# Gated delta net in chunks: new stage orders on every engine, key and query products of the scan apart, beta in masks and keys, outputs gated in one pass

### What is the reference?

```python
def step(S, inp):                       # one token; S is [b, head, 64, 128]
    qt, kt, vt, bt, gt = inp
    S = S * jnp.exp(gt)[..., None, None]
    kv = jnp.einsum('bhk,bhkv->bhv', kt, S)
    delta = (vt - kv) * bt[..., None]
    S = S + jnp.einsum('bhk,bhv->bhkv', kt, delta)
    ot = jnp.einsum('bhk,bhkv->bhv', qt, S)
    return (S, ot)
...
q = _l2norm(q) * SCALE                  # q, k, v: projection, causal conv of 4 taps, silu
k = _l2norm(k)
_, os_ = jax.lax.scan(step, S0, (qs, ks_, vs, bs, gs))     # 512 tokens, 12 heads
...
var = jnp.mean(o * o, axis=-1, keepdims=True)
o = o * jax.lax.rsqrt(var + 1e-05) * g_norm_weight
o = o * g * jax.nn.sigmoid(g)           # g = hidden_states @ Wg
return o.reshape(b, l, VD) @ Wo
```

### What does the change do?

The common list of stages is replaced by one list for each engine. The key products with the state (`key_part`) are issued ahead of the next mask's products, the product with the inverse (`unknowns`) ahead of the query products (`query_part`) for chunks 0 and 1. On DVE the differences `rb` come right behind the solve (chunk 0: with the key sums between), and `scale` of the chunk before comes behind them; `rms(1)` comes ahead of `levels(2)`. The factor beta leaves the eviction of the unknowns, which becomes one copy for each group of four heads; it is multiplied into the keys' decay factor (`dec`), and into the masks: for chunks 2 and 3 into the decay mask `dt` on POOL, ahead of `gram`, whose own pass on POOL goes; for chunks 0 and 1 into `pt` by one more pass on POOL. The outputs of chunks 0 to 2 are scaled and gated by 12 DVE instructions of 128x128 in place of one DVE pass and one POOL pass of 128x1536.

```diff
-        ksq, qsq = dl_a[:, 0:HW // 2], dl_a[:, HW // 2:HW]
+
+        def squares(c):
+            a = dl_a if c < 2 else qse_a
+            return a[:, 0:HW // 2], a[:, HW // 2:HW]
+
...
         def k_banks(c):
-            return few_banks if c == 1 else PS[6:8]
+            return [PS[6:8], few_banks, PS[2:4], PS[2:4]][c]
...
-        stages = []
-        for c in range(NT):
-            if c:
-                stages.append(("gate", c - 1))
-            stages.append(("levels", c))
-            if c == 0:
-                stages += [("values", 1), ("scale_v", 0)]
-            if c + 1 == NT:
-                stages += [("enter_stats", 1), ("rms", c - 1), ("enter_norm", 1), ("enter_h", 1), ("gate", c)]
-            elif c:
-                stages.append(("rms", c - 1))
-            if c + 1 < NT:
-                stages.append(("subst", c + 1))
-            if c:
-                stages.append(("scale", c - 1))
-            if c + 1 == NT:
-                stages += [("enter_q", 1), ("enter_k", 1), ("enter_qkv", 1)]
-            if c + 2 < NT:
-                stages += [(name, c + 2) for name in ("keys", "queries", "key_scale", "query_scale", "mask")]
-            stages.append(("scan", c))
-            if c == 0:
-                stages.append(("scale_v", 1))
-            if c + 1 == NT:
-                stages.append(("square", c))
-            if c:
-                stages.append(("project", c - 1))
-            if c + 2 < NT:
-                stages += [("gram", c + 2), ("attend", c + 2), ("scale_v", c + 2)]
-        stages += [("rms", NT - 1), ("scale", NT - 1), ("project", NT - 1)]
...
-                     + [("conv", 3), ("values", 0), ("gram", 1), ("attend", 1), ("conv", 4)] + stages)
-        for c in range(NT):
-            pe_stages.insert(pe_stages.index(("project", c)), ("turn_out", c))
-        pe_stages.insert(pe_stages.index(("gram", 2)), ("gate_first", 0))
-        for c in range(1, NT):
-            pe_stages.insert(pe_stages.index(("gate", c)), ("gate_first", c))
-        pe_stages.remove(("gram", 3))
-        pe_stages.insert(pe_stages.index(("project", 0)), ("gram", 3))
-        pe_stages.remove(("gate_first", 2))
-        pe_stages.insert(pe_stages.index(("project", 1)), ("gate_first", 2))
-        act_stages = [("conv", 0)] + first + [("conv", 1)] + second + [("conv", 2), ("conv", 3)] + stages
-        dve_stages = [("conv", 0)] + first + [("conv", 1)] + second[:2] + [("subst", 0)] + second[2:] + [("conv", 2), ("gram", 1), ("attend", 1)] + stages
-        dve_stages.remove(("gram", 3))
-        dve_stages.insert(dve_stages.index(("project", 0)), ("gram", 3))
+                     + [("conv", 3), ("values", 0), ("gram", 1), ("attend", 1), ("conv", 4)])
+        pe_stages += [("levels", 0), ("values", 1), ("keys", 2), ("queries", 2), ("key_part", 0), ("mask", 2), ("unknowns", 0), ("query_part", 0),
+                      ("outputs", 0), ("gate_first", 0), ("gram", 2), ("attend", 2), ("gate", 0)]
+        pe_stages += [("levels", 1), ("keys", 3), ("queries", 3), ("key_part", 1), ("mask", 3), ("unknowns", 1), ("query_part", 1),
+                      ("outputs", 1), ("turn_out", 0), ("gram", 3), ("project", 0), ("attend", 3), ("gate_first", 1), ("gate", 1)]
+        pe_stages += [("levels", 2), ("key_part", 2), ("query_part", 2), ("unknowns", 2),
+                      ("outputs", 2), ("turn_out", 1), ("gate_first", 2), ("project", 1), ("gate", 2)]
+        pe_stages += [("levels", 3), ("enter_norm", 1), ("gate_first", 3), ("gate", 3), ("enter_qkv", 1),
+                      ("key_part", 3), ("query_part", 3), ("unknowns", 3), ("outputs", 3),
+                      ("turn_out", 2), ("project", 2), ("turn_out", 3), ("project", 3)]
+        act_stages = [("conv", 0)] + first + [("conv", 1)] + second + [("conv", 2), ("conv", 3)]
+        act_stages += [("levels", 0), ("values", 1), ("keys", 2), ("queries", 2), ("mask", 2),
+                       ("unknowns", 0), ("key_scale", 2), ("query_scale", 2), ("query_part", 0)]
+        act_stages += [("gate", 0), ("levels", 1), ("rms", 0), ("keys", 3), ("queries", 3), ("mask", 3),
+                       ("unknowns", 1), ("key_scale", 3), ("query_scale", 3), ("query_part", 1), ("project", 0)]
+        act_stages += [("gate", 1), ("rms", 1), ("levels", 2), ("query_part", 2), ("unknowns", 2), ("project", 1)]
+        act_stages += [("gate", 2), ("levels", 3), ("enter_stats", 1), ("rms", 2), ("enter_norm", 1), ("enter_h", 1), ("gate", 3),
+                       ("enter_q", 1), ("enter_k", 1), ("enter_qkv", 1), ("query_part", 3), ("unknowns", 3),
+                       ("square", 3), ("project", 2), ("rms", 3), ("scale", 3), ("project", 3)]
+        dve_stages = [("conv", 0)] + first + [("conv", 1)] + second[:2] + [("subst", 0)] + second[2:] + [("conv", 2), ("gram", 1), ("attend", 1)]
+        dve_stages += [("levels", 0), ("subst", 1), ("keys", 2), ("differences", 0), ("queries", 2), ("key_scale", 2),
+                       ("outputs", 0), ("gram", 2), ("attend", 2)]
+        dve_stages += [("levels", 1), ("rms", 0), ("subst", 2), ("differences", 1), ("keys", 3), ("queries", 3), ("scale", 0), ("key_scale", 3),
+                       ("outputs", 1), ("gram", 3), ("project", 0), ("attend", 3), ("rms", 1)]
+        dve_stages += [("levels", 2), ("subst", 3), ("differences", 2), ("scale", 1), ("outputs", 2), ("project", 1)]
+        dve_stages += [("levels", 3), ("enter_stats", 1), ("rms", 2), ("enter_norm", 1), ("enter_h", 1), ("scale", 2), ("enter_qkv", 1),
+                       ("differences", 3), ("outputs", 3), ("square", 3), ("project", 2), ("scale", 3), ("project", 3)]
         pool_stages = [("mask", 0), ("conv", 0), ("gram", 0), ("mask", 1), ("conv", 1), ("gram", 1), ("mask", 2)]
-        for name, c in stages:
-            if name != "mask":
-                pool_stages.append((name, c))
-            if name == "gram" and c + 1 < NT:
-                pool_stages.append(("mask", c + 1))
-
+        pool_stages += [("levels", 0), ("scale_v", 0), ("decay_state", 0), ("scale_queries", 0), ("scale_v", 1), ("scale_decays", 2),
+                        ("scale_queries", 1), ("gram", 2), ("mask", 3), ("scale_v", 2), ("rms", 0)]
+        pool_stages += [("decay_state", 1), ("scale_decays", 3), ("rms", 1), ("gram", 3), ("scale_v", 3)]
+        pool_stages += [("decay_state", 2), ("rms", 2), ("enter_q", 1), ("enter_k", 1), ("enter_qkv", 1), ("scale", 3)]
...
+                        elif g == 0:
+                            pe.wait_ge(k_sq, at(b, k_sq, 2 * (c + 1)))
...
                     pe.wait_ge(t_in, at(b, t_in, 16 * 16 * (c + 1)))
-                    pe.wait_ge(bm_ready, at(b, bm_ready, NG * (c + 1)))
+                    if c >= 2:
+                        pe.wait_ge(gd_ready, at(b, gd_ready, NG * (c + 1)))
...
-                def scan(c):
+                def state_products(c, first, done, banks):
 
                     sl = slice(c * P, (c + 1) * P)
+                    for n, (g, j) in enumerate(BY_ROWS):
+                        if n == LOWER_FROM:
+                            pe.wait_ge(lower_ps, lower())
+                        h, rows = key_row(g, j)
+                        last = mm(banks[g][:, j * P:(j + 1) * P], qk_t[rows, first + h // 2, sl], state[rows, h // 2, :], start=True, stop=True)
+                        if n == UPPER_DONE:
+                            last.then_inc(lower_ps, 1)
+                        if n == LAST[g]:
+                            last.then_inc(done, 1)
+
+                def key_part(c):
+
                     pe.wait_ge(s_ready, at(b, s_ready, 2 * c + 1))
                     if c + 1 == NT:
                         pe.wait_ge(h_ready, at(b, h_ready, ENTER[1] + 1))
+                    pe.wait_ge(lv_sb, at(b, lv_sb, L_SB * (c + 1)))
+                    if c == 0:
+                        pe.wait_ge(v_tok, at(b, v_tok, HD))
+                    else:
+                        pe.wait_ge(gate_ready, at(b, gate_ready, NG * (c if c + 1 < NT else NT)))
+                    state_products(c, NP, ks_ps, ks_banks)
+
+                def query_part(c):
+
                     if c + 2 < NT:
-                        pe.wait_ge(k_sq, at(b, k_sq, 2 * (c + 3)))
-                    else:
-                        pe.wait_ge(lv_sb, at(b, lv_sb, L_SB * (c + 1)))
-                        pe.wait_ge(gate_ready, at(b, gate_ready, NG * (c if c + 1 < NT else NT)))
-                    for name, done, banks in (("ks", ks_ps, ks_banks), ("qs", qs_ps, low_banks)):
-                        if name == "qs" and c + 2 < NT:
-                            pe.wait_ge(q_sq, at(b, q_sq, 2 * (c + 3)))
-                            pe.wait_ge(dt_ready, at(b, dt_ready, NG * (c + 3)))
-                        elif name == "qs" and c + 1 == NT:
-                            pe.wait_ge(qk_f, at(b, qk_f, 2, 1))
-                            pe.wait_ge(v_ready, at(b, v_ready, 1, 1))
-                        for n, (g, j) in enumerate(BY_ROWS):
```

(111 more changed lines are left out.)

16 lines of the change are left out of this document (6 added, 10 removed).

### Where does the old version spend its time?

One profiled execution on the slowest core, in us unless ns is written; L12 is line 12 of the kernel. 1 busy time (PEld: TensorE's weight loads), 2 busy tenths in 40 slices (PEclk: granted clock), 3 DMA queues, 4 the chain that ended last, 5 costly groups with the idle time before them and its releaser, 6 DMA issues.

```text
span 3026.3 us, 67182 instructions
## 1 busy us (share of the span) xinstructions
PE 2553.4 (84%) x24722; PEld 1754.3 (58%) x24722; DVE 1856.5 (61%) x4392; ACT 1577.2 (52%) x3528; POOL 931.5 (31%) x641
## 2 busy tenths in 40 slices
PE   4888889888898888888888888888888888888888
PEld 2546755467554775556645566455764566644675
DVE  4377563775637656576645765467654676646666
ACT  0475534844348554474545744457444674446644
POOL 2044230542206331154302433034330343304422
PEclk8999999989999899999999998999989998999989
DMA  6101030010400113001220003101031011210102
GB/s 217 57 6 18 12 119 30 8 18 10 145 5 10 16 21 134 4 12 17 62 90 4 16 14 93 62 1 17 12 93 62 1 17 17 89 62 4 18 15 91
DMA packets 232972, 128.72 MB, mean 43 GB/s; under 512 B 177884, under 2 KB 220260, under 8 KB 225668
## 3 DMA queue, kind: packets, MB, share of 16 engines
q1 hardware_dynamic: 227792, 118.11, 14.1%
q10 hardware_dynamic: 4836, 6.03, 0.5%
HBM read 86.95 MB, written 37.11 MB: 41 GB/s over the span
## 4 chain that ended last, share of the span: by engine, by line
PE 34%; DVE 19%; issue 17%; ACT 14%; POOL 8%; DMA 5%; SPq 2%; POOLq 0%; ACTq 0%; DVEq 0%
PE bank L692 4%; DVE small L1333 4%; PE bank L899 3%; DVE blk_t L1335 3%; PE bank L683 3%; ACT arena L1599 3%; PE bank L609 3%; PE bank L1009 2%; PE bank L928 2%; DVE mx L1141 2%; ACT vq L1607 2%; DMA vq<-k_rows 2%; PE bank L536 2%; PE bank L498 2%; ACT arena L1600 2%
## 5 line engine op out<-in xcount | busy, mean ns | idle before, releaser
L498 PE MATMUL bank<-mask_k,ident_bf 128*128 128x512 bf16 x1464 | 358.8, 381 | 5.5 <-ACT arena L1674 5.5
L1285 DVE SCALAR_TENSOR_TENSOR arena<-bank,conv,arena 128x510 f32<-128x510 f32 (+1 forms) x384 | 284.1, 747 | 55.9 <-ACT arena L1600 33.4
L1848 POOL TENSOR_TENSOR arena<-arena 128x511 f32<-128x511 f32 x192 | 243.3, 1271 | 180.2 <-DVE arena L1285 179.3
L1856 POOL TENSOR_TENSOR arena<-upto,gk 128x1536 f32<-128x1536 f32 x32 | 88.1, 2753 | 651.3 <-DVE beta L1278 651.3
L758 PE MATMUL bank<-h_t,arena 128*128 128x512 f32 x384 | 211.1, 642 | 56.5 <-DVE arena L1285 56.5
L1141 DVE TENSOR_REDUCE mx<-bank 128x2 f32<-128x768 f32 (+3 forms) x187 | 201.5, 1122 | 61.9 <-PE bank L537 58.8
L498 PEld LDWEIGHTS bank<-mask_k,ident_bf 128*128 128x128 bf16 x1464 | 132.6, 98 | 155.0 <-issue 19.2
L1900 POOL TENSOR_TENSOR arena<-arena,ogt 128x1536 f32<-128x1536 f32 x24 | 82.4, 3434 | 416.7 <-DVE arena L1414 416.7
L1563 ACT ACTIVATE arena<-bank 128x384 f32<-128x384 f32 (+1 forms) x384 | 167.2, 560 | 58.0 <-PE bank L595 57.2
L536 PE MATMUL bank<-vq 128*128 128x512 bf16 (+3 forms) x544 | 131.1, 330 | 59.4 <-issue 31.2
L953 PE MATMUL bank<-state,vq 64*128 64x128 f32 x1536 | 115.6, 305 | 52.9 <-ACT arena L1674 48.2
(11 more groups left out here) (293 smaller groups left out, 6012.9 us busy)
## 6 DMA issues: line engine op xcount, KB each, us to landing
vq<-q_rows SPq DMA_DIRECT2D x18, 1024.0 KB, 7.6
vq<-k_rows SPq DMA_DIRECT2D x18, 1024.0 KB, 10.9
arena<-w_bounce SPq DMA_DIRECT2D x16, 1024.0 KB, 8.0
q_rows<-qkp SPq DMA_DIRECT2D x81, 128.0 KB, 2.4
k_rows<-qkp SPq DMA_DIRECT2D x81, 128.0 KB, 2.4
arena<-in_L_attn_Wv_dram SPq DMA_DIRECT2D x8, 768.0 KB, 11.1
t<-t_bounce SPq DMA_DIRECT2D x256, 12.0 KB, 1.7
x<-t_bounce SPq DMA_DIRECT2D x256, 12.0 KB, 1.8
```

The source lines that it names most:

```text
L498: mm(PS[bank][:, :], ident_bf[:, :], mask_k[:, :, :].rearrange("p h w -> p (h w)"), start=True, stop=True)
L1285: ins = V.scalar_tensor_tensor(a[:, k:T], ps[:, 0:T - k], conv[:, n, 3 - k:4 - k], a[:, k:T], ALU.mult, ALU.add)
L1848: G.tensor_tensor(acc[:, n % 4, 1:T], acc[:, n % 4, 1:T], acc2[:, n % 3, 0:T - 1], ALU.add).then_inc(taps_added, 1)
```

### How long did it take before?

| | before |
|---|---|
| median of 3 runs | 3034.77 us (3030.7 to 3035.86) |
| profiled execution: its time, its span | 3028.05 us, 3026.3 us |
| PE busy | 2553.4 us, 84% |
| DVE busy | 1856.5 us, 61% |
| ACT busy | 1577.2 us, 52% |
| POOL busy | 931.5 us, 31% |
| chain that ended last: PE, DVE, issue, ACT, POOL, DMA | 34%, 19%, 17%, 14%, 8%, 5% |

### What did the forecast say?

PE was taken as busiest in the scan stages, idling on DVE and what DVE holds up on ACT. Savings of 15 us a row, 120 us in all, less 15 us for POOL, gave 2930 us, range 2890 to 2980 us.

### What happened to the run time?

Change in run time: -3.9%.

| | before | after |
|---|---|---|
| median | 3034.82 us, 4 runs | 2913.81 us, 4 runs (2909.32 to 2917.35) |
| ratio, 95% interval | | 0.9609 (0.9591 to 0.9628) |
| profiled execution: time, span | 3028.05 us, 3026.3 us | 2909.32 us, 2907.6 us |

What follows compares the result with a forecast made beforehand.

Steps and rivals of the forecast that it cites:

- Chunk 1, 9 us forecast: Scan of chunk 1: PE's 7.93 us gap goes and some 9 us are saved in each row.
- The cause given for chunk 1: Chunk 1: differences put right behind the solve on DVE, and ACT's masks no longer waiting for the key sums.
- The squares: Chunk 1: POOL loses the 3.42 us pass and gets the squares, for which DVE waits 3.54 us, done earlier.
- Chunk 2, 4 us forecast: Chunk 2: 1.75 us sum, small followers and 1.76 us scaling leave the differences' way; about 4 of 4.82 us gap go.
- Chunk 0, 2 us forecast: Chunk 0: the unknowns are evicted while PE makes query products, saving about 2 us.
- The 15 us taken off for POOL: Whole kernel: 15 us deducted from the 120 us saving for POOL passes that now meet DVE products more often.
- the stretch of chunk 3 and the next row's entry: Chunk 3: covered by the entry of the next row, so nothing counted there.
- The other side, near 3075 us by more POOL passes: Two more POOL passes delay chunk 2's masks and hold DVE products, costing 20 us a row; slower by over 0.2%: 0.05.

### Why was the prediction right, and where it was not?

The forecast was 2930 us, from a sum of 15 us for each of eight batch rows less 15 us in all; measured were 2913.81 us, ratio 0.9609 (0.9591 to 0.9628), that is 14.8 us a row in the trace.

The main cause of the outcome is the new order around the product with the inverse. With the orders of the kernel after and the work of the kernel before the kernel took 2947.18 us, which is 2.76% of the 3.91%. In the batch row that was read it closes PE's waits of 7.93 us in chunk 1, 2.06 us in chunk 0 and all but 0.57 us of the 4.82 us in chunk 2.

**Chunk 1, 9 us forecast.** Measured were 7.96 us in the mean, and the term hides two things. In the two rows where PE kept its full clock the stretch from `levels(1)` to `levels(2)` took 38.6 us, 10.8 us less than before; in the other six it took 40.8 to 43.6 us. A row of that kind, PE's timeline in the merges of `levels(1)` and behind:

```profile
1701.43 0.62 PE L864 MATMUL bank<-arena,bm 64*64 64x64 f32 x7
1703.64 1.65 PE L864 MATMUL bank<-arena,bm 64*64 64x64 f32 x14 [1.59 <-issue]
...
1707.73 2.82 PE L758 MATMUL bank<-ident,vq 128*128 128x128 f32 x12
1710.48 2.75 PE L922 MATMUL bank<-state,vq 64*128 64x128 f32 x24
```

and the stretches around it (length, PE, weight load, DVE, ACT, POOL busy with counts, then granted clock, DMA share, GB/s):

```profile
1697.00:1701.50 4.50, 4.12 (x126) 2.90 (x127) 4.21 (x12) 2.67 (x9) 1.47 (x2) 1.00 0.09 27
1701.50:1707.70 6.20, 4.61 (x49) 4.45 (x48) 5.45 (x23) 1.94 (x5) 0.00 (x0) 0.60 0.00 0
1707.70:1713.10 5.40, 5.40 (x37) 4.98 (x36) 2.54 (x7) 3.29 (x9) 0.00 (x0) 0.52 0.14 39
1713.10:1735.00 21.90, 21.85 (x197) 17.96 (x195) 16.70 (x41) 11.29 (x29) 11.40 (x7) 1.00 0.15 15
```

PE stands 1.59 us in the middle of a group of products for no cause that the profile names ("issue"), the granted clock goes to its lower level, 1.2 GHz, and the transposes take 2.82 us in place of 1.53. Such a stand of about 1 us is there in three rows of the kernel before too, and cost nothing there: PE only came later to its wait and waited 2.7 to 3.9 us in place of 7.9 us, and the stretch took 49.2 to 49.5 us in all eight rows. The kernel before had its low clock behind the wait itself, here in one row of it:

```profile
1403.40:1411.40 8.00, 0.07 (x3) 0.06 (x2) 7.83 (x12) 2.71 (x8) 3.86 (x2) 0.69 0.17 33
1411.40:1414.20 2.80, 2.80 (x24) 2.61 (x24) 2.70 (x11) 0.71 (x3) 0.99 (x1) 0.50 0.29 27
...
1418.90:1433.00 14.10, 14.10 (x138) 12.10 (x138) 7.73 (x13) 4.56 (x10) 6.07 (x5) 1.00 0.05 6
```

That is the kernel before: PE is idle for nearly all of 8.0 us, the granted clock in the 2.8 us behind it is 0.50, and it is back at 1.00 soon after. The Trainium skill, "TensorE: Matmul & The Clock Gate", section "What's actually happening", says that the throttled state is the default and that activity releases it; the two stretches agree, 0.50 behind the idle time and 1.00 after products. How much the clock costs was measured: with products that nobody reads issued in the two gaps of the kernel before, a row gained 0.9 us in chunk 1 where the clock stayed full and 1.9 us in chunk 2, and the kernel as a whole took 3046.13 us (1.0051, 1.0025 to 1.0078); in four of its rows the fill was longer than what was left of the wait. The gap cost by its length and only a little by the clock. Now that PE has no slack in this stretch, a stand and the fall of the clock with it cost 2 to 5 us together, 1.0 to 1.6 us of it the stand.

**The cause given for chunk 1.** The forecast put its gain down to the differences behind the solve on DVE and to ACT's masks, and gave the unknowns ahead of the query products only the 2 us of chunk 0. That step failed. With DVE's order alone undone the kernel took 2980.38 us, 67 us more, and chunk 1 44.31 us in place of 41.44; with the order of PE and ACT in chunks 0 and 1 undone it took 3009.62 us, 96 us more, chunk 1 took 46.99 us, and PE stood up to 5.1 us ahead of the state update. So without the moves on PE and ACT only 2.4 of the 7.96 us are saved in chunk 1. The 67 and the 96 us do not add up to the 121 us, as the moves are links of one chain: differences, unknowns, their eviction, state update. Taking either back leaves PE waiting in the chain, at another place; with the old order on PE and ACT, ACT's evictions also waited for sums that the new DVE order makes later: chunk 0 took 44.09 us, 3.4 us more than in the kernel before, which is some 27 of the 96 us. Of the PE part the smaller share hangs on the key products ahead of the mask: 9 us as measured (2923.30 us with that move undone), about 27 us by an estimate from rows at the same granted clock.

**The squares.** The forecast said that DVE's 3.54 us wait for the squares would go because POOL loses the 3.42 us gating pass. The wait did go, but not for that: with the gating in two passes again the kernel took 2912.43 us, no difference. With beta multiplied in behind the masked products again the 3.54 us came back. Beta's passes waited for DVE in POOL's in-order list, and the squares waited behind them.

**Chunk 2, 4 us forecast.** Measured were 4.85 us. The sum of squares, the small instructions behind it and the scaling left the way of the differences, as forecast; the shorter eviction of the unknowns (one copy for each group in place of four products) was not in the sum, and PE waits 1.86 us for it where it is undone.

**Chunk 0, 2 us forecast.** Measured were 3.89 us in the mean. In the row that the forecast read, the stretch went from 39.91 to 37.65 us, 2.26 us, as forecast. The mean is larger since the rows differ: before, five of the eight had a granted clock of 0.96 in this stretch, after, two have 0.95. The clock is not all of it: at 1.00 the stretch took 39.2 to 40.0 us before and 36.1 or 37.7 us after, and four rows of the kernel after lack the 1.11 us wait for the differences. A single row was too small a sample for the term.

**The 15 us taken off for POOL.** The mechanism showed on DVE at one place: an addition of 0.29 us took 2.09 us and ended with the POOL pass beside it. The Trainium skill, "GPSIMD Engine Reference", section "Specifications", names that sharing: the SBUF interfaces are shared, with contention for DVE instructions with two SBUF inputs. The trace agrees: the addition, and beta's product of 1.81 us before the change, have two such inputs, and a reduction beside a POOL pass kept its 0.95 us. That it costs PE anything was not shown. PE waited 7.9 us in all for a product behind this addition, but a sum of squares of 1.74 us, which the new order moved there, stands between the two; with DVE's order undone the addition took 1.73 us in every row and PE did not wait there. What did come back are 1.9 us a row outside the three chunks: 0.52 us ahead of `levels(0)`, and 1.35 us in the stretch of chunk 3 and the next row's entry, which the forecast counted at nothing. No run here isolates them. That they make 15 us in eight rows, the sum taken off, is luck. The three chunks together gave 16.7 us a row where 15 us were forecast, so the forecast came out 16 us too high.

**The other side, near 3075 us by more POOL passes.** It did not come. The two new passes go into chunk 0. There POOL had been idle for 13.98 us ahead of beta's passes in the kernel before:

```profile
1380.87 3.04 POOL L1863 TENSOR_TENSOR arena<-arena,beta 128x512 f32<-128x512 f32 x3 [13.98 <-DVE arena L1315]
```

In the kernel after they run in the same part of chunk 0 (L1901), and the stretch from `levels(0)` to `levels(1)` is 3.89 us shorter with them in place:

```profile
1322.13 2.90 POOL L1901 TENSOR_TENSOR arena<-arena,beta 128x1536 f32<-128x1536 f32 x1
...
1332.45 2.76 POOL L1901 TENSOR_TENSOR arena<-arena,beta 128x1536 f32<-128x1536 f32 x1
```

### What carries over to other kernels?

When a busy engine stands still in a chain across three engines, look at each in-order list for work that stands ahead of the link and does not belong to it, and move all links at once: undone one at a time, the moves here brought back 67 and 96 us, while all the new orders together saved 85 us with the old work. A kernel with one move undone can clash with the moves that stay, as the 44.09 us of chunk 0 show, and it can run at another granted clock; so compare it stretch by stretch, with the kernel before too, and at the same clock. A factor that can be multiplied into an operand made earlier takes a pass off the chain even where the number of passes stays the same. Merging the scaling and the gating into one pass brought nothing in the measured time.

### What did the runs show of the hardware?

PE stood 1.0 to 1.6 us inside one group of 24 products in `levels(1)` in six of the eight rows of the kernel after, with no wait that the profile names, and each time the granted clock fell to the lower level between 0.3 and 3.7 us after the stand began. Within a kernel the stand is always at the same place of the group. With the key products behind the mask again the clock stayed at 1.00 through chunk 1 in six of eight rows, and the stretch took 40.5 us in them.

The DMA packets of the traces tell what goes with the stand. A packet of 16 KB on the instruction queue q8 comes near this place in every row. In the two rows of the kernel after without a stand it had landed 7.9 and 8.3 us after the first product of `levels(1)`; in the six with one it landed at 9.7 to 10.2 us, and PE went on 1.4 to 1.5 us after the landing. The same holds in the traces of all eight kernels: in the rows where it landed by 8.3 us there is no stand, in those where it landed at 8.9 us or later PE stands 0.2 to 1.6 us there. So the stand is most likely PE waiting for its instructions. This is read from traces alone; no run moved this packet, and why it comes late in some rows stays open.
